# Gate and up projections as three BF16 matmuls each, and a 64-column causal mask for the softmax maxima

**Profile.** The page is one execution under the profiler, slowest core; times in us unless marked ns, Lnnn a source line. Parts: engine busy times, 40 slices in busy tenths (PEclk is TensorE's granted clock), DMA queues, the critical chain, the costliest instruction groups (busy, mean ns, idle before and its releaser), DMA issues.

```text
span 853.0 us, 16241 instructions
## 1 busy us (share of the span) xinstructions
PE 756.1 (89%) x5562; PEld 384.2 (45%) x5562; DVE 556.9 (65%) x1372; ACT 457.1 (54%) x919; POOL 484.8 (57%) x711
## 2 busy tenths in 40 slices
PE   3689899899999999889789799999999999899985
PEld 1224344444444444434344255555655556555511
DVE  4334646445454545446888688878888888778664
ACT  1456656566666576562034565555465565556682
POOL 4544637365656656573753755758566584354452
PEclk9699999999999999999758799999999999999965
DMA  2996747375766666621913233241432424312051
GB/s 80 125 148 70 91 66 77 68 89 75 90 83 75 87 75 88 75 47 41 235 29 46 92 54 123 91 131 71 117 125 94 126 74 116 131 69 108 25 149 49
DMA packets 73490, 76.83 MB, mean 90 GB/s; under 512 B 10473, under 2 KB 66146, under 8 KB 73408
## 3 DMA queue, kind: packets, MB, share of 16 engines
q1 hardware_dynamic: 68896, 70.75, 43.8%
q0 software_dynamic: 3552, 4.24, 1.9%
q10 hardware_dynamic: 960, 0.79, 0.8%
HBM read 13.37 MB, written 6.92 MB: 24 GB/s over the span
## 4 chain that ended last, share of the span: by engine, by line
PE 37%; DVE 8%; issue 4%; ACT 4%; POOL 3%; SPq 3%; DMA 2%; POOLq 0%; ACTq 0%; DVEq 0%
PE ring_mr_pv L1076 7%; PE av_er L1057 5%; PE ring_mr_pv L1035 4%; DVE ffn_stack L1662 4%; PE misc L1117 3%; PE misc L1125 3%; PE ring_mr_pv L1031 3%; ACT q_stack_probs L1285 2%; SPq L730 2%; PE misc L1003 2%; DMA token_list<-token,pos 1%; PE av_er L838 1%; PE misc L1085 1%; DVE prep_project L1653 1%; POOL q_stack_probs L2007 1%
## 5 line engine op out<-in xcount | busy, mean ns | idle before, releaser
L1174 ACT ACTIVATE squares_experts<-ring_mr_pv 128x512 f32<-128x512 f32 x320 | 183.1, 603 | 141.7 <-PE ring_mr_pv L822 135.6
L1285 ACT ACTIVATE q_stack_probs<-av_er 128x512 f32<-128x512 f32 x320 | 175.2, 596 | 140.0 <-PE av_er L1057 138.2
L1662 DVE TENSOR_REDUCE ffn_stack<-ring_mr_pv 128x1 f32<-128x512 f32 (+3 forms) x352 | 206.3, 633 | 18.3 <-PE ring_mr_pv L1035 15.4
L1866 POOL TENSOR_SCALAR_AFFINE_SELECT squares_experts<-squares_experts 128x640 f32<-128x640 f32 (+2 forms) x192 | 86.9, 482 | 125.5 <-ACT squares_experts L1174 125.3
L2007 POOL TENSOR_SCALAR_AFFINE_SELECT q_stack_probs<-q_stack_probs 128x512 f32<-128x512 f32 x128 | 82.4, 664 | 95.5 <-ACT q_stack_probs L1285 94.9
L822 PE MATMUL ring_mr_pv<-q_stack_probs,k_stack_tiles 96*128 96x512 bf16 (+3 forms) x512 | 112.1, 310 | 4.8 <-DMA q_stack_probs<-parts_rows 4.8
L1031 PE MATMUL ring_mr_pv<-mask,ident_b 64*128 64x128 bf16 (+2 forms) x704 | 109.8, 256 | 7.3 <-DVE ffn_stack L1662 6.8
L838 PE MATMUL av_er<-squares_experts,v_ones_stack 128*32 128x512 f32 (+3 forms) x1024 | 96.1, 448 | 6.8 <-POOL squares_experts L1866 6.8
L822 PEld LDWEIGHTS ring_mr_pv<-q_stack_probs,k_stack_tiles 96*128 96x128 bf16 x512 | 46.2, 103 | 80.0 <-issue 42.7
L879 PE MATMUL misc<-xnT_tanh,ffn_stack 128*128 128x512 f32 x96 | 53.9, 644 | 1.5 <-DVE ffn_stack L1380 0.7
L2049 POOL DMA_INDIRECT expert_out<-sg_tile_out,gate_route x39 | 41.7, 1070 | 23.0 <-DVE sg_tile_out L1717 16.0
(11 more groups left out here) (219 smaller groups left out, 1398.6 us busy)
## 6 DMA issues: line engine op xcount, KB each, us to landing
k_stack_tiles<-squares_experts SPq DMA_DIRECT2D x39, 578.0 KB
q_stack_probs<-parts_rows SPq DMA_DIRECT2D x90, 128.0 KB
k_stack_tiles<-parts_rows SPq DMA_DIRECT2D x90, 128.0 KB
prep_project<-prep_project SPq DMA_DIRECT2D x36, 64.0 KB
ffn_stack<-prep_project SPq DMA_DIRECT2D x36, 64.0 KB
x_all<-L_attn_hidden_states SPq DMA_DIRECT2D x8, 256.0 KB, 8.4
rows<-sg_tile_out SPq DMA_DIRECT2D x8, 256.0 KB, 2.3
squares_experts<-L_ffn_W SPq DMA_DIRECT2D x1, 2048.0 KB
```

The lines of the kernel that those rows point to most:

```text
L1174: nc.scalar.activation(squares[:, c % 2, slot], ring[:, n % RING], ACT.Square)\
L1285: nc.scalar.activation(probs[:, u % 2, group_at(n)].rearrange("p h q -> p (h q)"), er[:, n % ER], ACT.Exp, scale=EXP_SCALE).then_inc(exp_d ...
L1662: nc.vector.tensor_reduce(maxima[:, i, h0:h0 + heads], mr[:, (MB * b + n) % MR, 0:heads * keys].rearrange("p (h k) -> p h k", h=heads), AX ...
L1866: g.affine_select(out=view, in_=view, compare_op=ALU.is_ge, fill=0.0, base=0, pattern=pattern, channel_multiplier=-1).then_inc(masked1.sem, 1)
```

**Starting point.**

| what | value |
|---|---|
| median of 3 runs | 855.62 us |
| profiled execution, its own time | 854.77 us |
| its span in the trace | 853.0 us |
| TensorE busy | 756.1 us (89%) |
| VectorE busy | 556.9 us (65%) |
| ScalarE busy | 457.1 us (54%) |
| GpSimd busy | 484.8 us (57%) |
| matmul line L1031, the mask of the maxima | 704 instructions, 109.8 us busy |
| matmul line L879, gate and up | 96 instructions, 53.9 us busy |
| mean granted TensorE clock | 0.933 of full |

**Task.**

```python
# layer 0
xn = layernorm(x)
s  = linear_attention(xn)             # 16 heads, scores squared, causal
gate = xn @ (w_gate_int / 127).T      # int32 weights in -127..127, 384 hidden columns
up   = xn @ (w_up_int / 127).T
x = x + s * silu((silu(gate) * up) @ (w_down_int / 127).T)
# layer 1
xn = layernorm(x)
scores = where(causal, q @ k.T / sqrt(8), -inf)   # 16 query heads of size 8, 4 key heads, 512 keys
s = softmax(scores) @ v @ Wout + bout
x = x + s * silu(top1_expert_ffn(rmsnorm(xn)))    # 8 experts, hidden 512
```

**Patch.** The weights of gate and up stay whole numbers in BF16, and the input `xnT` is split into three BF16 parts (`xn_part1`, `xn_rest`, `xn_part2`, `xn_part3`), two copies on ScalarE and two subtractions on VectorE per batch element, at steps 35 to 38 of the turn before. A product is then three BF16 matmuls of 128 x 512 that accumulate. The scale 1/127 goes into the tanh and, cubed, into `down_T`. For the maxima's mask, each of the two matmuls of a bank covers 64 key columns for each head where it covered 128; the two constant matrices on GpSimd are built to fit, with six more selections once.

```diff
@@ -876,8 +881,12 @@
 
             def gate_up(kind, b, u):
                 bank = take(kind, b, u)
-                pe.matmul(bank, gate_up_T[:, (NC if kind == "up" else 0) + u], xnT[:, b % 2], start=True, stop=True)\
-                    .then_inc(made[kind].sem, 1)
+                if kind == "gate" and u == 0:
+                    wait_for(pe, xn_split, b, 3)
+                weights = gate_up_T[:, (NC if kind == "up" else 0) + u]
+                for part in range(PARTS // 2):
+                    last = pe.matmul(bank, weights, xn_parts[:, part], start=(part == 0), stop=(part == PARTS // 2 - 1))
+                last.then_inc(made[kind].sem, 1)
 
             def down(b):
                 bank = take("f", b, 0)
@@ -1019,7 +1028,7 @@
                 if n == 0:
                     wait_for(pe, stack_in, b, STACK2_IN - 1)
                     if b == 0:
-                        pe.wait_ge(masks_done, 10)
+                        pe.wait_ge(masks_done, 16)
                 if MB * b + n >= MR:
                     wait_for(pe, max_done, b, n - MR)
                 else:
@@ -1028,8 +1037,9 @@
 
                 row = 64 * (h0 // GH)
                 for half in range(2):
-                    pe.matmul(bank[:, :, keys - P:keys], ident_b[row:row + 64, half],
-                              mask[row:row + 64, half, None, :].to_broadcast([64, heads, P]),
+                    begin = keys - P + 64 * half
+                    pe.matmul(bank[:, :, begin:begin + 64], ident_b[row:row + 64, half],
+                              mask[row:row + 64, half, None, :].to_broadcast([64, heads, 64]),
                               start=(half == 0), stop=False, skip_group_check=True)
                 for h in range(heads):
                     last = pe.matmul(bank[:, h, :],
@@ -1177,7 +1187,8 @@
             def copy_xn(b):
                 bank = misc_wait(act, "xnT", b, 0)
                 if b >= 2:
-                    wait_for(act, made["up"], b - 2, NC - 1)
+                    wait_for(act, made["v1"], b - 2, 0)
+                    wait_for(act, xn_split, b - 2, 1)
                 nc.scalar.copy(xnT[:, b % 2], bank).then_inc(xnT_done.sem, 1)
 
             def part1(b, k):
@@ -1196,11 +1207,23 @@
                         act.dma_start(k_stack1[FD * r:FD * r + FD, 4 * half:4 * half + 4, :],
                                       parts[64 * half:64 * half + 64, 1, part, 0, :]).then_inc(first_in[half], 16)
 
+            def xn_part1(b):
+                wait_for(act, xnT_done, b, 0)
+                if b > 0:
+                    wait_for(act, made["up"], b - 1, NC - 1)
+                nc.scalar.copy(xn_parts[:, 0], xnT[:, b % 2]).then_inc(xn_split.sem, 1)
+
+            def xn_part2(b):
+                wait_for(act, xn_split, b, 1)
+                nc.scalar.copy(xn_parts[:, 1], gate_tanh).then_inc(xn_split.sem, 1)
+
             def tanh_gate(b, u):
                 bank = misc_wait(act, "gate", b, u)
-                if b > 0 or u > 0:
+                if u > 0:
                     wait_for(act, gate_silu_done, b, u - 1)
-                nc.scalar.activation(gate_tanh, bank, ACT.Tanh, scale=0.5).then_inc(gate_tanh_done.sem, 1)
+                else:
+                    wait_for(act, xn_split, b, 3)
+                nc.scalar.activation(gate_tanh, bank, ACT.Tanh, scale=GATE_TANH_SCALE).then_inc(gate_tanh_done.sem, 1)
 
             def copy_v1(b):
                 bank = misc_wait(act, "v1", b, 0)
@@ -1241,6 +1264,11 @@
                         part1(t + 1, PART1_AT.index(step))
                     if t == -1 and step == 8:
                         stack_first_keys()
+                if batch(t + 1):
+                    if step == SPLIT_XN_AT:
+                        xn_part1(t + 1)
+                    if step == SPLIT_XN_AT + 2:
+                        xn_part2(t + 1)
                 if batch(t):
                     if step == V1_AT + 1:
                         copy_v1(t)
@@ -1364,14 +1392,25 @@
 
             def ffn_weights():
                 dve.wait_ge(w_sem, 5 * 16)
-                nc.vector.tensor_scalar(w_rows, w_int, INT_SCALE, None, ALU.mult).then_inc(w_scaled, 1)
+                nc.vector.tensor_copy(w_rows, w_int).then_inc(w_scaled, 1)
                 for n in range(3 * NC):
                     dve.wait_ge(w_turned, n + 1)
                     src = ring[:, n % RING, 0:P]
                     if n < 2 * NC:
                         nc.vector.tensor_copy(gate_up_T[:, n], src).then_inc(w_copied, 1)
                     else:
-                        nc.vector.tensor_scalar(down_T[:, n - 2 * NC], src, 0.5, None, ALU.mult).then_inc(w_copied, 1)
+                        nc.vector.tensor_scalar(down_T[:, n - 2 * NC], src, DOWN_SCALE, None, ALU.mult).then_inc(w_copied, 1)
+
+            def xn_rest(b):
+
+                wait_for(dve, xn_split, b, 0)
+                if b > 0:
+                    wait_for(dve, gate_silu_done, b - 1, NC - 1)
+                nc.vector.tensor_tensor(gate_tanh, xnT[:, b % 2], xn_parts[:, 0], ALU.subtract).then_inc(xn_split.sem, 1)
+
+            def xn_part3(b):
+                wait_for(dve, xn_split, b, 2)
+                nc.vector.tensor_tensor(xn_parts[:, 2], gate_tanh, xn_parts[:, 1], ALU.subtract).then_inc(xn_split.sem, 1)
 
             def gated(b, u):
                 wait_for(dve, gate_tanh_done, b, u)
@@ -1590,6 +1629,11 @@
                 if batch(t + 1):
                     if step in REST_AT:
                         rest_of(t + 1, REST_AT.index(step))
+                if batch(t + 1):
+                    if step == SPLIT_XN_AT + 1:
+                        xn_rest(t + 1)
+                    if step == SPLIT_XN_AT + 3:
+                        xn_part3(t + 1)
                 if batch(t):
                     if step - 2 in GATE_AT:
                         gated(t, GATE_AT.index(step - 2))
@@ -1919,11 +1967,17 @@
                     pool.wait_ge(masks_done, 2 + 4 * tile_row)
                     for half in range(2):
                         g.affine_select(out=mask[rows, half], in_=mask[rows, half], compare_op=ALU.is_ge, fill=BIG,
-                                        base=64 * half, pattern=[[-1, P]], channel_multiplier=1).then_inc(masks_done, 1)
+                                        base=0, pattern=[[-1, 64]], channel_multiplier=1).then_inc(masks_done, 1)
                         g.affine_select(out=ident_b[rows, half], in_=ident_b[rows, half], compare_op=ALU.not_equal,
                                         fill=1.0, base=64 * half, pattern=[[-1, P]], channel_multiplier=1)\
                             .then_inc(masks_done, 1)
-                pool.wait_ge(masks_done, 10)
+                for tile_row in range(2):
+                    rows = slice(64 * tile_row, 64 * tile_row + 64)
+                    pool.wait_ge(masks_done, 10 + 3 * tile_row)
+                    for view, fill in ((mask[rows, 1], BIG), (ident_b[rows, 1, 0:64], 1.0), (ident_b[rows, 1, 64:P], 0.0)):
+                        g.affine_select(out=view, in_=view, compare_op=ALU.is_ge, fill=fill, base=62,
+                                        pattern=[[0, 64]], channel_multiplier=-1).then_inc(masks_done, 1)
+                pool.wait_ge(masks_done, 16)
                 g.iota(number[:], [[1, TILES]], base=0, channel_multiplier=0, allow_small_or_imprecise_dtypes=True)\
                     .then_inc(masks_done, 1)
                 g.iota(token[:], [[P, B * NB]], base=0, channel_multiplier=1).then_inc(masks_done, 1)
```

More of the change, by code:

```diff
@@ L25 @@
 INT_SCALE = float(np.float32(1.0 / 127.0))
+GATE_TANH_SCALE, DOWN_SCALE = 0.5 * INT_SCALE, 0.5 * INT_SCALE ** 3
 QUADS = H // 4
@@ L84 @@
 SMALL_AT, TURN_SMALL_AT, COMBINE_AT = (6, 8, 14, 16, 18), 27, 27
+SPLIT_XN_AT = 35
 V1_AT, OT1_AT, S1_AT, XN2_AT, LG_AT = 9, 15, 17, 29, 35
@@ L365, in program @@
         b1_T = sb("b1_T", [P, E, EC])
-        mask = sb("mask", [P, 2, P], BF16)
+        mask = sb("mask", [P, 2, P // 2], BF16)
         ident_b = sb("ident_b", [P, 2, P], BF16)
@@ L384, in program @@
         r_prep = region("prep_project", 6656)
-        r_ffn = region("ffn_stack", 4224)
+        r_ffn = region("ffn_stack", 4608)
         r_squares = region("squares_experts", 10240)
@@ L401, in program @@
         xn = r_prep.take([P, NB, D])
-        gate_up_T = r_ffn.take([D, 2 * NC, P])
+        gate_up_T = r_ffn.take([D, 2 * NC, P], BF16)
+        xn_parts = r_ffn.take([D, PARTS // 2, T], BF16)
         down_T = r_ffn.take([P, NC, D])
@@ L509, in program @@
         gate_done = count("gate_done", 1)
+        xn_split = count("xn_split", 4)
         stack1_in = [count(f"stack1_in{g}", STACK_IN) for g in range(2)]
@@ L1613, in first_step @@
                 if t == 1 and step == 4:
-                    dve.wait_ge(masks_done, 12)
+                    dve.wait_ge(masks_done, 18)
                     nc.vector.tensor_scalar(eighths[:], number[:, 0:E], 1.0 / E, None, ALU.mult).then_inc(eighths_done, 1)
```

**After the run.** New time over old: 0.9902, so faster.

The changed kernel took 848.21 us (median of 19 runs, 844.70 to 856.55) against 857.61 us of the kernel before in the same sessions (19 runs, 851.44 to 862.23). The ratio is 0.9902, 95% interval 0.9882 to 0.9922: 9.4 us, 1.0% faster. The prediction had 841 us.

A forecast was written before the change was run, and what follows sets the result against it. The prediction took TensorE to bound both stages. From 855.6 us it took 10 for gate and up and 6 for the mask, giving 839.6, taken as 841 for waits at the stages' ends; 8 times in 10 between 831 and 851.

The forecast's parts named there:

- 6 by the mask: Mask matmuls: 6.8 us counted in full, 2.3 us as a third of the one-head banks' half; VectorE takes some back, 6 left.
- 1.4 taken off: Whole run: the summed 839.6 us was taken as 841 for gains that fall into waits at the stages' ends.
- Both stages are held by TensorE.: Both stages: TensorE, busy 46.4 and 48.2 of 50 us, sets the turn; shortening its list shortens the turn, less others' hold-ups.
- A float32 product is 0.96 us and three BF16 parts are 0.64.: Gate and up: 0.32 us saved on each of 48 products, 15 us of TensorE in all.
- I take 80% of that: 10 us.: Gate and up: of 15 us, 3 us charged for scores late to a bank, 80% of the rest taken: 10 us.
- At 64 columns the weight load may set the pace; I count a third there.: One-head banks' mask matmuls: weight load does not shrink, so a third of their half of 13.7 us counts, 2.3 us.
- TensorE is granted less clock in parts of the stages, 864 us.: Stages: shorter bursts and more waits cut TensorE's clock; 3% of 800 us costs 24 us. Slower by over 1%: chance 0.05.

**Why the prediction was right on the whole and wrong in its parts.**

The prediction forecast 841 us, 14.6 us less than before: 10 us by gate and up, 6 by the mask, 1.4 taken off. Measured were 9.4 us less, 848.21 us, inside the range of 831 to 851.

**Main cause.** The mask is what the time fell by: TensorE streams half of its columns, and the products of gate and up added nothing to be seen beside it. On one chip the whole change took 850.8 us, the mask alone 851.1 (their difference is known to about 4 us either way) and the kernel before 861.2. The last part of the span, from the first output product on, was 346.8, 346.7 and 347.2 us in three traces with 128 mask columns and 342.7, 342.8 and 342.4 in three with 64 and the old products. In the two traces of the whole change it was 345.8 and 345.0: lost clock in one turn took about 2 us of it back (below). With the mask alone the last part was 4.1 us shorter, which is less than half of the 10 to 14 us that it gained on two chips; what the rest is stays open. And gate and up alone, on another chip, gained 7.8 us, so "nothing" holds only beside the mask.

The forecast of the sum was near by luck: of its 16 us, 10 were given to gate and up, which brought 0.3 beside the mask, and 6 to the mask, which brought 10 to 14 alone.

**"Both stages are held by TensorE."** This was the step that failed. It was read from busy shares, 46.4 and 48.2 of 50 us. In two turns of the second stage at full clock TensorE's busy time fell by 1.7 and 1.8 us, and the turns by 0.8 and 0.0; over five such turns it fell by 8.3 us, and they by 3.5. With the mask's matmuls left out altogether TensorE's busy time in the same two turns fell by about 2 us more each, and the turns changed by -0.7 and +0.2 us. A list that is busy 93% of the time had enough waits in it to take up more than half of what was saved.

**"A float32 product is 0.96 us and three BF16 parts are 0.64."** Right: the slot became 0.66 us, and the 15 us of TensorE's work did go.

**"I take 80% of that: 10 us."** This term was mis-sized: beside the mask it was worth about 0.3 us of the run. Three losses are seen in the traces. First, new waits inside a turn: in four full-clock turns the changed kernel took 43.5, 43.5, 43.5 and 42.9 us where the mask alone with the old products took 43.8, 43.8, 43.8 and 43.4. That is 0.3 to 0.5 us of the 1.9 that six products save in a turn. The largest single new wait is the split's own. The prediction said that its instructions lay at steps where neither engine is the limit. True of their busy time, not of their place: VectorE's last subtraction waited 3.67 us for a ScalarE copy that stood behind a square that waited for TensorE, and TensorE then idled 0.86 us for 0.30. With the two instructions one step earlier it idled 0.30 again and a turn was 0.2 to 0.4 us shorter. Second, the queue between the stages: the changed kernel ended its first stage earlier and issued the experts' loads 4.75 us earlier, yet the transfers behind them began 0.41 us later, since eight loads held the queue 16.1 us where they had held it 10.9. The stretch from the last down product to the first output product took 122.9 to 123.3 us for 119.5. With these loads moved behind the stacks it took 119.4 us, 3.5 less. The changed kernel then took 845.5 us, 5.3 less, of which the traces give another 2.2 to the clock of one later turn; the kernel before took 861.6 us for 861.2 by the same move. Not all of it is gate and up's: with the mask alone that stretch also shrank, from 120.7 and 121.9 us to 117.8. Third, the clock of that later turn, below.

**"At 64 columns the weight load may set the pace; I count a third there."** Wrong in mechanism: a 64-column mask matmul adds 0.02 to 0.03 us to the chain where one of 128 added 0.06. So the full 1.7 us of a turn were saved on TensorE. Part of them did not arrive where a stretch stands behind VectorE's reductions and its other work. In the kernel before one such stretch runs from 672.60 us, where TensorE's last product before it ends, to 684.38, where TensorE's next one on the chain begins: 11.78 us. In the changed kernel the same stretch runs from 673.01 to 684.79, 11.78 us again. The second stage was 4.1 us shorter with the mask alone, not far from the forecast 6, and 1.0 and 1.8 in the two traces of the whole change.

**"TensorE is granted less clock in parts of the stages, 864 us."** This was the strongest way to the slower side. It did happen, at about a tenth of its size. The forecast put it at 24 us. In the fifth turn of the second stage the kernel before ran at full clock and took 50.8 us. The changed kernel stood 2.36 and 2.25 us waiting for a transfer there in its two traces, was at half clock for 10.2 us around and after it, and took 53.5 and 53.3 us; with the mask alone it was at half clock for 3.4 us and the turn took 51.5 and 51.0. All eight traces with 64 mask columns or none lose clock in this turn, beside a wait of 2.25 to 3.30 us; the three with 128 do not, and there the wait was 1.9 to 2.0 us. That the saved work made TensorE's wait there longer, and the wait brought the clock down, is argued from this pattern; no run isolates it, and why it was 10.2 us in one kernel and 3.4 in another is open.

Between the stages the clock explains less. Over the turns there the granted clock was 0.75 in the first trace of the changed kernel and 0.79 in that of the kernel before; with the experts' loads moved behind the stacks it was 0.77. The stretch was 3.8 us longer at 0.75, but TensorE's busy time in it fell from 104.8 to 101.0 us and its idle time rose from 14.7 to 22.3 us; waits filled it, and not slower matmuls.

**What stays open.** The parts don't add up. Gate and up alone gave 0.75% (0.4 to 1.1), the mask alone 1.5%, and both together 1.55% on one chip and 0.98% on another. The mask's 10 to 14 us on two chips are more than the 4.1 us of its second stage. Some of it may lie in the first stage, which has no mask matmul: there the two traces of the kernel before had 317.3 and 326.0 us, three of the mask's kernels 314.9, 317.5 and 313.6. In both traces of the kernel before ScalarE stood still at one place of the fifth turn of the first stage, 3.16 and 5.10 us, although TensorE had made a bank of scores in between, and that turn took 44.7 and 48.3 us; in the three traces of the mask's kernels it took 43.8. The transfer queue was held there by one issue in all five, for 6.8 and 8.1 us in the first two and 8.1, 7.4 and 5.9 us in the others, so a long issue alone does not bring the stop. Whether the kernel before meets such stops more often, by the timing or the placing of its program and data, which every variant shifts, is only argued here; no run isolates it. It is the rival to the mask's columns for the greater part of the gain.

**What to carry to other kernels.**

A busy share of 93% doesn't make an engine the limit: price a shorter instruction by the wait that will end last in its place, and expect a fraction where several lists run in lock-step (here 3.5 us of the 8.3 taken from TensorE over five turns). A small helper instruction costs by the list position it takes: behind one that waits for a burst it hands that wait on to a second engine and back to the first. Where a stage ends in bulk loads on the queue that also issues the next stage's first transfers, time won in the stage can be held there until the loads are moved behind them. Work saved on TensorE can also come back as lost clock at the next long wait: compare the granted clock turn by turn, and not only its mean over the run.

**What the runs showed of the hardware.**

A BF16 matmul of 64 columns with its own load of 128 weight columns added 0.02 to 0.03 us to the chain, one of 128 columns 0.06 us; the load did not show. The Trainium skill ("TensorE: Matmul & The Clock Gate", Back-to-back issue gap) gives for a single matmul's gap about 60 cycles up to 64 columns and 134 at 128, and for a sustained stream about 81 ns at 128 columns. By the first two figures a 64-column matmul costs about half of one with 128, and the trace agrees, 0.03 and 0.06 us; the 81 ns do not hold here, where two half-arrays work side by side.

The eight loads of 256 KB took the issuing queue 10.7 to 11.3 us in seven traces and 15.0 to 17.1 us in the four others. In the two traces of the mask alone with early loads they took 10.7 and 10.8 us, and the next two issues took 3.7 and 3.9 us for their usual 1.1. So an issue does not take a fixed time here: in the seven other traces that issue these loads ahead of the stacks, the ten issues together took 2.5 to 6.3 us longer than in the kernel before. What sets the amount was not isolated.

A stop of ScalarE coincided, in both traces of the kernel before, with a long packet on the queue that the profile names instruction. Transfers of the kernel before with late loads, from 281 to 292 us (packets, MB, share of 16 engines):

```profile
q8 instruction: 1, 0.02, 4.7%
```

4.7% of 16 engines over 11 us are 8.3 us for one packet of 0.02 MB. The timeline of the same execution:

```profile
286.25 0.38 PE L822 MATMUL ring_mr_pv<-q_stack_probs,k_stack_tiles 96*128 96x512 bf16 x1
...
291.24 1.08 ACT L1174 ACTIVATE squares_experts<-ring_mr_pv 128x512 f32<-128x512 f32 x2 [5.10 <-PE ring_mr_pv L822]
```

A bank of scores was ready at 286.63 us, ScalarE squared nothing until 291.24, and TensorE then waited 1.75 us for ScalarE. In the other trace of the kernel before such a packet took 6.7 us and ScalarE stood 3.16 us. That the packet was ScalarE's missing program is a guess from the timing: in a trace of the mask alone a packet took 7.9 us, from 280.7 us on, and the turn was no longer than its neighbours.
